# Recurrence layer and int8 layer on 8 cores: weight splits moved to VectorE, start-up, transposes and the last pair's products reordered

### Which function is being tuned?

```python
lam = sigmoid(log_lambda_raw)
x_b = einsum('btd,ed->bte', x, Wb) + bb
h   = scan over t of  h = lam * h + (1 - lam) * x_b
z   = layernorm(einsum('btd,ed->bte', h, Wc) + bc + x) * gamma + beta
x   = layernorm(x + z)
# int8 layer
lhs_scale = max(|x|, per row) / 127;  rhs_scale = max(|rhs|, per column) / 127
q_lhs, q_rhs = clip(round(x / lhs_scale)), clip(round(rhs / rhs_scale))
y = layernorm(x + (q_lhs @ q_rhs) * lhs_scale * rhs_scale)
```

### Which lines change?

VectorE makes the second parts of all weights (quarters 2 and 3 of Wb, and all of Wc's), which GpSimd shared before; ScalarE makes the unsummed first parts of Wc apart from the summed ones, and semaphores are split to match. The first scans stand ahead of bb's parts on VectorE, and the bias row is done in two halves, the second behind the first block product. The transpose of an even tile's q is issued ahead of a store. The rows of scales are copied out of PSUM by ScalarE. The int8 product of tile 0 moves into chunk 1; five products of the last pair stand ahead of the int8 product of tile NT - 4, with the work of VectorE and ScalarE at the end reordered, and the last two tiles of x go to buffers of their own (xrow), loaded earlier. GpSimd adds bc to both of the first tiles before beta. The diff, cut:

```diff
+        def xrow(i):
+
+            return X[i % 2] if i < NT - 2 else XT[i % 2][:]
...
                 def load_x(i):
-                    if i >= 2:
+                    if i >= NT - 2:
+                        e.wait_ge(a_xh, i + 1)
+                        e.wait_ge(g_xl, i + 1)
+                    elif i >= 2:
                         e.wait_ge(v_r1, i - 1)
                     else:
                         wc_gone(0)
-                    e.dma_start(X[i % 2], bass.AP(xd, i * 128 * D, [[D, 128], [1, D]])).then_inc(ld_x[i % 2], 16)
+                    e.dma_start(xrow(i), bass.AP(xd, i * 128 * D, [[D, 128], [1, D]])).then_inc(ld_x[i % 2], 16)
...
-                for c in range(NCH):
-                    if c:
+                for c in range(NCH - 1):
+                    if c > 1:
                         store_y(2 * c - 2)
-                    if c + 1 < NCH:
-                        load_x(2 * c + 2)
+                    load_x(2 * c + 2)
                     if c == 0:
                         turn_r(5)
                     if c + 3 < NCH:
...
                         load_xT(2 * c + 7)
                     if c == 0:
                         turn_r(7)
-                    if 0 < c < NCH - 1:
+                    if c == 1:
+                        store_y(0)
+                    turn_q(2 * c)
+                    if c:
                         store_y(2 * c - 1)
-                    turn_q(2 * c)
-                    if c + 1 < NCH:
-                        load_x(2 * c + 3)
+                    load_x(2 * c + 3)
                     turn_q(2 * c + 1)
+                turn_q(NT - 2)
+                store_y(NT - 4)
+                turn_q(NT - 1)
                 for i in range(NT - 3, NT):
...
-                def wb_lo(n):
-                    e.wait_ge(a_wh, n + 2)
-                    e.tensor_tensor(quarter(wbl, n), stq(n), quarter(wbh, n), OP.subtract).then_inc(g_wl, 1)
...
-                x_lo(0)
-                x_lo(1)
-                wb_lo(2)
-                wb_lo(3)
-                x_lo(2)
-                x_lo(3)
-                wc_lo_raw(0)
-                wc_lo_sum(0)
-                for r in range(4):
+                    e.tensor_tensor(xrow(i), xrow(i), bet[:], OP.add).then_inc(g_xb, 1)
+
+                for m in range(4):
+                    x_lo(m)
+                for r in range(7):
                     g_lo(0, r)
-                wc_lo_raw(1)
-                wc_lo_sum(1)
-                for r in range(4, 7):
-                    g_lo(0, r)
-                for n in range(2, 4):
-                    wc_lo_raw(n)
-                    wc_lo_sum(n)
-                x_rows(0)
-                x_rows(1)
+                x_bc(0)
+                x_bc(1)
+                x_beta(0)
+                x_beta(1)
...
+                def bias_row(h):
+
+                    idx = 0
+                    for u, m, us in (((qT[0], 2, 2), (qT[1], 0, 4)), ((qT[0], 3, 2), (junk, 1, 6)))[h]:
+
+                        e.wait_ge(v_bb, us)
+                        for t, (uo, wt) in enumerate(((0, wsh), (512, wsh), (0, wsl))):
+                            for kk in range(4):
+                                if m == 2 and t == 0:
+                                    e.wait_ge(a_cr, 2 * kk + 2)
+                                if m == 2 and t == 2:
+                                    e.wait_ge(v_cr, 2 * kk + 1)
+                                if m == 0 and t == 2:
+                                    e.wait_ge(v_cr, 2 * kk + 2)
+                                if m == 3 and t == 0:
+                                    e.wait_ge(a_cs, kk + 1)
+                                if m == 3 and t == 2:
+                                    e.wait_ge(v_cs2, kk + 1)
+                                ins = e.matmul(ps3[h][:], u[:, uo + kk * 128:uo + (kk + 1) * 128],
+                                               wcomb(wt, m, kk), start=(idx == 0), stop=(idx == 23))
+                                idx += 1
+                    ins.then_inc(p_bc, 1)
...
+                bias_row(0)
+                for c in range(NCH - 1):
+                    mm1(c + 1, 3)
+                    for r in range(3):
                         prod(c, r)
-                    if 0 < c < NCH - 1:
+                        if c == 0 and r == 0:
+                            bias_row(1)
+                    if c == 1:
+                        mm3(0, 0)
+                        mm3(0, 1)
+                    prod(c, 3)
+                    prod(c, 4)
+                    if c:
                         mm3(2 * c - 1, 0)
                         mm3(2 * c - 1, 1)
                     prod(c, 5)
...
                         if c == 0:
                             scale_row()
                         mm1(c + 2, 2)
-                    if c == NCH - 1:
-                        mm3(2 * c - 1, 0)
-                        mm3(2 * c - 1, 1)
-
-                    mm3(2 * c, 0, ps3 if c < NCH - 1 else ps1)
-                    mm3(2 * c, 1, ps3 if c < NCH - 1 else ps1)
+                        if c:
+                            mm3(2 * c, 0)
+                            mm3(2 * c, 1)
+
+                for r in range(5):
+                    prod(NCH - 1, r)
+                mm3(NT - 4, 0)
+                mm3(NT - 4, 1)
+                prod(NCH - 1, 5)
+                prod(NCH - 1, 6)
+                mm3(NT - 3, 0)
+                mm3(NT - 3, 1)
+
+                mm3(NT - 2, 0, ps1)
+                mm3(NT - 2, 1, ps1)
                 mm3(NT - 1, 0)
                 mm3(NT - 1, 1)
...
+                def wc_lo_raw(n):
+
+                    e.wait_ge(a_cr, 2 * n + 2)
                     e.scalar_tensor_tensor(wcomb(wsl, 2, n), ST[n][:, 0:512], omc[:, n:n + 1], wcomb(wsh, 2, n),
-                                           OP.mult, OP.subtract).then_inc(v_cl, 1)
-                    e.wait_ge(a_ch, 3 * n + 3)
+                                           OP.mult, OP.subtract).then_inc(v_cr, 1)
+                    e.tensor_tensor(wcombs(wsl, 0, 2, n), ST[n][:, D:2 * D].rearrange("p (m f) -> p m f", m=2),
+                                    wcombs(wsh, 0, 2, n), OP.subtract).then_inc(v_cr, 1)
+
+                def wc_lo_sum(n):
+                    e.wait_ge(a_cs, n + 1)
                     e.wait_ge(v_T, 4 * n + 4)
-                    e.tensor_tensor(wcombs(wsl, 5, 7, n), WT[n % 2][:, 1024:2048].rearrange("p (m f) -> p m f", m=2),
-                                    wcombs(wsh, 5, 7, n), OP.subtract).then_inc(v_cl, 1)
+                    e.tensor_tensor(wcombs(wsl, 3, 7, n), WT[n % 2].rearrange("p (m f) -> p m f", m=4),
+                                    wcombs(wsh, 3, 7, n), OP.subtract).then_inc(v_cs2, 1)
...
+                w_lo(2)
                 e.wait_ge(v_om, 6)
                 e.wait_ge(v_id, 1)
+                e.wait_ge(v_set, 11)
+                scan(0)
+                w_lo(3)
+                scan(1)
+                wc_sums(0)
+                scan(2)
+                scan(3)
+                carry(0)
+                sum1(0)
+                sum2(0)
 
                 for n, (u, dst) in enumerate(((bbc[:, 0:4], qT[0]), (bbc[:, 4:8], qT[1]), (u12, junk))):
                     ub = u.unsqueeze(2).broadcast_to([128, 4, 128])
                     e.tensor_copy(blocks(dst[:, 0:512]), ub).then_inc(v_bb, 1)
                     e.wait_ge(v_bb, 2 * n + 1)
                     e.tensor_tensor(blocks(dst[:, 512:1024]), ub, blocks(dst[:, 0:512]), OP.subtract).then_inc(v_bb, 1)
-                e.wait_ge(v_set, 11)
-                scan(0)
-                scan(1)
-                scan(2)
-                wc_sums(0)
-                scan(3)
-                carry(0)
-                sum1(0)
-                wc_lo(0)
-                sum2(0)
+                wc_lo_raw(0)
                 wc_sums(1)
                 sum4(0)
-                wc_lo(1)
+                wc_lo_raw(1)
+                wc_lo_sum(0)
                 scan(4)
                 wc_sums(2)
+                wc_lo_raw(2)
+                wc_lo_sum(1)
+                wc_sums(3)
+                wc_lo_raw(3)
                 scan(5)
-                wc_lo(2)
-                wc_sums(3)
-                wc_lo(3)
+                wc_lo_sum(2)
+                wc_lo_sum(3)
                 rhs_max(0)
+                bc_add(0)
                 scan(6)
+                bc_add(1)
...
-                e.wait_ge(p_cs, 1)
-
-                e.wait_ge(a_rq, 6)
-                for h in range(2):
-                    e.tensor_copy(csr[:, h * 512:(h + 1) * 512], ps3[h][:]).then_inc(v_csr, 1)
                 scan(10)
-                mm3_evac(0)
...
+                    if c == 1:
+                        mm3_evac(0)
...
+                evac(NCH - 1, 0)
+                norm1_t(NT - 3)
+                q_round(NT - 4)
+                evac(NCH - 1, 1)
+                norm1_r(NT - 3)
+                evac(NCH - 1, 2)
+                evac(NCH - 1, 3)
```

(37 more changed lines are left out.)

### Where does the old version spend its time?

One profiled execution on the slowest core, in us unless ns is written; L12 is line 12 of the kernel. 1 busy time (PEld: TensorE's weight loads), 2 busy tenths in 40 slices (PEclk: granted clock), 3 DMA queues, 4 the chain that ended last, 5 costly groups with the idle time before them and its releaser, 6 DMA issues.

```text
span 1613.8 us, 30559 instructions; the slowest of 8 cores (1606.4 to 1613.8 us)
## 1 busy us (share of the span) xinstructions
PE 1504.0 (93%) x9912; PEld 971.3 (60%) x9912; DVE 1271.5 (79%) x1974; ACT 819.6 (51%) x1416; POOL 812.7 (50%) x432
## 2 busy tenths in 40 slices
PE   4576999999999999999999999999999999999965
PEld 3434656666666666666656666666666666656622
DVE  6888777788777778877877788787777877777775
ACT  4435445454554545555545554554555545445445
POOL 5553455545554555564545545554545564554540
PEclk9797999999999999999999999999999999999988
DMA  8234132223313223232132332222223222132221
GB/s 279 92 92 113 53 92 59 86 92 79 86 61 91 81 64 92 79 92 85 61 92 62 83 92 80 86 66 86 84 61 93 79 93 85 60 92 53 66 66 53
DMA packets 107516, 135.67 MB, mean 84 GB/s; under 512 B 79712, under 2 KB 79712, under 8 KB 106976
## 3 DMA queue, kind: packets, MB, share of 16 engines
q1 hardware_dynamic: 107072, 133.72, 28.2%
q10 hardware_dynamic: 288, 0.01, 0.0%
HBM read 81.27 MB, written 33.55 MB: 71 GB/s over the span
## 4 chain that ended last, share of the span: by engine, by line
PE 55%; DVE 17%; ACT 11%; issue 8%; DMA 7%; DVEq 1%; SPq 1%; ACTq 0%; POOL 0%; POOLq 0%
PE psb L449 28%; PE psa L395 17%; PE psc L470 9%; DMA qT<-qb 6%; ACT junk L901 3%; DVE pool L604 3%; DVE pool L658 2%; DVE pool L654 2%; DVE pool L628 2%; DVE stats L636 2%; ACT pool L931 2%; ACT junk L926 2%; ACT stats L895 1%; ACT ah L874 1%; DVE pool L601 1%
## 5 line engine op out<-in xcount | busy, mean ns | idle before, releaser
L314 POOL TENSOR_TENSOR al<-gS,ah 128x512 bf16<-128x512 f32 x160 | 219.3, 1371 | 558.8 <-ACT ah L874 558.2
L470 PE MATMUL psc<-qrs,qT 128*128 128x512 bf16 x1008 | 231.4, 383 | 46.1 <-DMA qT<-qb 31.0
L395 PE MATMUL psa<-xh,wbl 128*128 128x256 bf16 x1984 | 236.8, 273 | 0.0
L395 PE MATMUL psa<-xh,wbh 128*128 128x256 bf16 x1984 | 236.8, 273 | 0.0
L395 PE MATMUL psa<-xl,wbh 128*128 128x256 bf16 x1984 | 236.8, 273 | 0.0
L449 PE MATMUL psb<-wsh,ah 128*128 128x512 bf16 x896 | 231.0, 380 | 5.0 <-DVE pool L601 5.0
L329 POOL TENSOR_TENSOR pool<-pool,bcr 128x1024 f32<-128x1024 f32 x64 | 163.8, 2559 | 139.3 <-DMA pool<-x 129.8
L449 PE MATMUL psb<-wsh,al 128*128 128x512 bf16 x896 | 230.8, 380 | 0.0
L449 PE MATMUL psb<-wsl,ah 128*128 128x512 bf16 x896 | 230.8, 380 | 0.0
L395 PEld LDWEIGHTS psa<-xh,wbh 128*128 128x128 bf16 x1984 | 194.1, 98 | 35.5
L395 PEld LDWEIGHTS psa<-xl,wbh 128*128 128x128 bf16 x1984 | 194.2, 98 | 22.4
(11 more groups left out here) (117 smaller groups left out, 1972.1 us busy)
## 6 DMA issues: line engine op xcount, KB each, us to landing
XT<-xT SPq DMA_DIRECT2D x64, 512.0 KB, 4.4
pool<-x SPq DMA_DIRECT2D x64, 512.0 KB, 3.9
y<-pool SPq DMA_DIRECT2D x64, 512.0 KB, 3.1
pool<-wcT SPq DMA_DIRECT2D x4, 1024.0 KB, 10.4
pool<-wbT SPq DMA_DIRECT2D x3, 1024.0 KB, 14.8
pool<-rhsT SPq DMA_DIRECT2D x6, 512.0 KB, 4.1
pool<-wbT SPq DMA_DIRECT2D x2, 512.0 KB, 8.1
csr<-rhsT SPq DMA_DIRECT2D x2, 512.0 KB, 6.3
```

Of the source, the lines that this page charges most:

```text
L314: e.tensor_tensor(piece(al, r), PSRC[r], piece(ah, r), OP.subtract).then_inc(g_pl, 1)
L395: ins = e.matmul(ps1[b][:, jo * CT:(jo + 1) * CT], wt[:, kk * D + j * 128: kk * D + (j + 1) * 128], xt[:, kk * CT:(kk + 1) * CT], start=(i ...
L470: ins = e.matmul(ps[h][:], qT[i % 2][:, kk * 128:(kk + 1) * 128], qrs[:, kk * D + h * 512: kk * D + (h + 1) * 512], start=(kk == 0), stop= ...
```

### What were the times without the change?

| | |
|---|---|
| time, median of 3 runs | 1617.53 us (1616.05 to 1869.55) |
| the profiled execution: time, span of its slowest core | 1615.8 us, 1613.8 us |
| TensorE (PE) busy, of the span | 1504.0 us (93%) |
| VectorE (DVE) busy | 1271.5 us (79%) |
| ScalarE (ACT) busy | 819.6 us (51%) |
| GpSimd (POOL) busy | 812.7 us (50%) |
| mean granted TensorE clock, slowest core | 0.979 |

### What was predicted before the run?

TensorE was taken to set the pace from about 165 to 1540 us, waiting at both ends for VectorE, ScalarE and transfers. Terms 9 + 11 + 12 + 1 = 33 us, forecast as 30 us: 1587 us, range 1573 to 1603 us.

### Faster or slower?

The kernel now needs 0.95% less time.

| | median, us | range of the runs, us | against the kernel before |
|---|---|---|---|
| before | 1616.05 | 1615.78 to 1617.53 | |
| changed | 1600.72 | 1600.53 to 1602.65 | 0.9905 (0.9886 to 0.9925) |

What follows compares the result with a forecast made beforehand.

Steps and rivals of the forecast that it cites:

- Start, weights: Start: scans first and the bias row's first half needing only unsummed weights win 9 of 25 us of TensorE's waits.
- Start, wait for the scales filled: Start: the next pair's last block and three products fill TensorE's 13.9 us wait for the copied scales, winning 11 us.
- Middle: Middle: issuing the transpose ahead of the waiting store removes TensorE's 12.7 us of waits for turned q, winning 12 us.
- End: End: products fill the 15.27 us wait, but q comes some 6 us later; 0 to 3 us won, 1 in the sum.
- waits that return: Whole kernel: waits that go often return elsewhere, so the counted 33 us became a forecast gain of 30 us.

### Why was the prediction right in direction and twice too large?

**The main cause.** I forecast a gain of 30 us, to 1587 us, with 1603 us as the slow end of the range. The kernel is 15 us (1%) faster, at 1600.72 us: the direction held, and the time lies in the range only near its slow end. By stretches the start (to the block of the first product that opens chunk 3) is 13.2 us shorter, the middle (to chunk 31's last such block) 8.6 us shorter, and the end 7.6 us longer, which sums to 14.2 us. The start's gain goes with two parts of the change: with GpSimd making its old second parts of the weights again the start took 7.9 us more, with the int8 product of tile 0 back in chunk 0 4.9 us more, together 12.8 of the 13.2. The two halves of the bias row, ScalarE's separate first parts and its copy of the scales were not undone by themselves, so what they add is not known. The middle's gain is the transpose issued ahead of a store: with the store first again the middle took 1327.0 us (1325.2 before, 1316.6 changed) and the kernel 1611.54 us, 10.8 us more than the changed one. The end's loss is the moved products and what was reordered with them: with the old end put back the end took 92.9 us in place of 103.1 and the kernel 1588.02 us, 12.7 us less than the changed one.

**Start, weights (9 us forecast): right in size, in part by luck.** 13.2 less the 4.9 us of the other term leaves 8.3. The reason was only partly right. I put the 8.9 us wait for a scan down to the order of bb's parts and scans, but with bb's parts put back ahead of the scans in the changed kernel the start did not get longer (176.2 us), and the wait was 2.19 us. The long wait needed both, the order and GpSimd at work at the same time: the six instructions that make bb's parts took 12.6 us in the kernel before, 6.0 us in the changed one and 6.9 us in the old order with GpSimd off the weights. What VectorE's taking of the weights saves is the bias row's waits for weights, 14.6 us against 23.8 with GpSimd on them. I counted that shift as a cost; it was the gain.

**Start, wait for the scales filled (11 us forecast): 4.9.** The 13.9 us wait did go. But the block of chunk 2 that fills it has a wait of its own, for a scan on VectorE, and runs at half the clock behind it: in the changed kernel 5.22 us of idle, then 16 matmuls in 3.57 us at a granted clock of 0.50 (1.2 GHz), where a block's like third takes 1.91 us at 1.00 (2.4 GHz). Work moved into a wait only fills it if the work itself is ready then.

```profile
141.52 3.57 PE L379 MATMUL psa<-xh,wbh 128*128 128x256 bf16 x16 [5.22 <-DVE gS L570]
```

With the int8 product of tile 0 back in chunk 0 that block has no wait of its own, and TensorE stands 11.34 us for the scales. Part of the early start was also spent before that point: by chunk 1's block 3 TensorE was 18.1 us ahead, but the bias row's second half came after it (5.2 us) and the waits for the first pair's additions grew from 5.0 to 10.4 us.

**Middle (12 us forecast): 8.6, between 7 and 13 in kernels that share it.** The waits for turned q fell from 12.7 to 0.9 us as forecast. The step that was missing is what limits next: TensorE's waits for VectorE's additions, 5.4 us on one core and 9.4 us on another. By the trace, VectorE and GpSimd now meet within a chunk's pair of tiles (one sum on VectorE, line 598, takes 2528 ns on average, and 1519 ns with the store first); that this makes those waits is not tested apart.

**End (gain of 1 us forecast): a loss of 7.6.** This term had the wrong sign, and it is the step that failed most. I saw that the rounding of q would stand behind an addition that waits for GpSimd's row sum, and that it would come some 6 us later; it came 8.0 us later, counted from chunk 31's last block, where the end begins, and the addition waited 4.90 us. I stopped one step short: the statistics of tile 61 stand in the same queue, a store waits for ScalarE behind them, and the load of the last tile's x stands behind that store in SyncE's order. So a wait of 4.90 us became a second one of 9.70 us, and TensorE stood 9.94 us in the place that the change had filled. With that addition moved behind these statistics and the rounding, the end went from 103.1 to 97.8 us and the time to 1592.97 us, which shows that link. By the traces the other 5 us against the old end lie at the last two int8 products, which start 11.5 us apart in place of 7.3; no run undid that alone.

**Sum.** 9 + 11 + 12 + 1 = 33 us were counted and 8.3 + 4.9 + 8.6 - 7.6 = 14.2 us measured: 8.6 us of the gap are the end, 6.1 the filled wait, 3.4 the middle, 0.7 the weights. The 3 us that I took off for waits that return were far too few for a shortfall of 18.8.

What is not settled: how much of the 7.9 us that VectorE's weights save at the start is left at the end of the kernel, since the time of the kernel without them was only 3.2 us longer, with overlapping intervals.

### What carries over to other kernels?

When work is moved into a wait, follow what stands behind it in every in-order queue that it touches, SyncE's too, to the end of the chain: here a 4.9 us wait of VectorE passed through ScalarE, a store and a load, and came back twice as long. A transfer that is ready should not be issued behind one that still waits; that one order was worth 10.8 us of time. And before counting a shift from GpSimd to VectorE as added work, look at how long VectorE's small instructions take while GpSimd runs.

### What did the runs show of the hardware?

VectorE's shortest instructions can last as long as a GpSimd instruction that runs beside them. In the kernel before, one on 128x8 elements took 3.99 us inside GpSimd's 4.07 us; in the changed kernel, with GpSimd idle, the same instruction (now line 704) took 0.17 us. With GpSimd on the weights again, in the changed kernel, it took 3.89 us.

```profile
21.97 4.07 POOL L300 TENSOR_TENSOR wbl<-pool,wbh 128x2048 bf16<-128x2048 f32 x1 [5.24 <-ACT wbh L844]
22.07 3.99 DVE L694 TENSOR_SCALAR small<-small 128x8 f32<-128x8 f32 x1
```

```profile
20.53 0.17 DVE L704 TENSOR_SCALAR small<-small 128x8 f32<-128x8 f32 x1
```

The Trainium skill, on the page "SBUF — State Buffer", section "Who interferes with whom", says that VectorE and GpSimd share a pair of ports, and that of two instructions which both need it the later one blocks until the first is done. The trace agrees: the small instruction issued 0.10 us after GpSimd's and ended 0.02 us after it.
